# A three-term attention kernel on one core: out transposes in two banks, out products in one, and the weighing ahead of the scores

## The chip, the core and the metric

The kernel runs on one core of one Trainium2 chip. Its engines have one instruction stream each and meet through semaphores: TensorE multiplies (PE in the rows, PEld for its weight loads), VectorE (DVE) and ScalarE (ACT) read and write its results in PSUM, GpSimd (POOL) works in SBUF, and SyncE (SP) issues most transfers. The metric is the time of one execution on the device in microseconds.

## The reference

Two layers, each an attention and a feed-forward part, each part followed by a residual add and a layer norm, on activations of 2 x 1024 x 256. The change is in the first attention:

```python
qkv = hidden_states @ Wqkv_w.T + Wqkv_b            # H = 16, KV = 8, D = 128
q = q.reshape(B, S, H // 2, 2, D); k = k.reshape(B, S, KV // 2, 2, D)
v = v.reshape(B, S, KV // 2, 2 * D)                # k, v repeated twice over the heads
p1 = softmax(causal(q[..., 0] @ k[..., 0] * scale))
p2 = softmax(causal(q[..., 1] @ k[..., 1] * scale))
p = p1 - lam * p2
o = p @ v
o = o * rsqrt(mean(o * o) + EPS) * subln_w * (1 - LAMBDA_INIT)
return o.reshape(B, S, H * D) @ out_w.T + out_b
```

Behind it come a gated feed-forward part with a Walsh-Hadamard transform, a second attention with 16 heads of 16, and a mixture of eight experts with a shared one. They stay as they are.

## The kernel before

Every matrix product is made of three (`pass3`, lines 412 to 414): each operand is split into a high and a low part, and high x high, high x low and low x high are summed in PSUM. ScalarE makes the high part, VectorE or GpSimd the low one.

The first attention runs in passes, one for each batch (2) and key/value group (4), `attn0_group(b, g, out, last)`, written once for each engine. A pass has 16 steps: two heads of eight query tiles of 128 rows. Query tile i sees i + 1 blocks of 128 keys, so a step's work grows from one block to eight and starts again at step 8; the last pass of a batch takes the tiles of its second head in another order (`ORDER_LAST`). Three things run in a staggered way, with `TURN_LAG` 3 and `WEIGH_LAG` 4. In step s:

- scores of tile s (`scores`), two maps, into `ps[0]` and `ps[1]`; VectorE adds the mask and takes the row maximum of each (L1826), ScalarE the exponential with its sum (L1432);
- `mix(s - 1)`: VectorE makes the reciprocal of the sums and the coefficient of the second map (L1790, L1792), and GpSimd scales the second map and adds it to the first (L2301, L2304);
- `transpose_p(s - 3)`: TensorE turns the mixed weights into `ps[2]` (L929), ScalarE copies the high part (`high`, L1414), VectorE subtracts it for the low part (`low`, L1798);
- `weigh_values(s - 4)`: TensorE multiplies by the values into the first half of `ps[3]`, VectorE scales into `O` (`output`, L1803), ScalarE squares that for the norm (`squares`, L1419).

In steps 0 to 5 the values of the pass are projected (`project0`, `v_tiles`), biased on VectorE (L1830) and split on ScalarE and GpSimd. In passes 1 to 3 of a batch, the group before is projected out in steps 6 and 8 to 11 (`out0`, `project_out`): GpSimd normalises a tile of `O` into one of two buffers `On` (L2290), in an order written out by step (`ON_STEPS`: tiles 3 and 4 in step 8, 5 and 6 in step 9, 7 in step 10), ahead of the step's mixing; TensorE turns it (`out_transpose`, L857), ScalarE and VectorE split it (L1380, L1743), TensorE multiplies by the out weights (`out_product`), and VectorE adds the product to the residual `X` (L1785). In steps 8 to 11 there are two such tiles, one ahead of the step's weighing (`late` 0) and one behind it (`late` 1). The last group of a batch is projected out behind its pass (`attn0_out`, where the calls have `alone`).

The order on each engine is the order in which this code is written; each waits at its own semaphores, so an instruction that waits holds back everything behind it on its engine. PSUM has eight banks of 512 columns: `ring` names the four of `ps[0]` and `ps[1]`, which the maxima read; a tile of up to four blocks uses only the first half of each pair.

## Time and profile before

| | |
|---|---|
| median of 3 runs | 1613.2 us (1611.1 to 1613.23) |
| the profiled execution | 1612.6 us, its span 1610.8 |
| granted TensorE clock over the span | 0.993 |
| TensorE busy, weight loads | 95%, 82% |
| VectorE, ScalarE, GpSimd busy | 66%, 59%, 42% |
| chain that ended last | TensorE 66%, VectorE 13%, ScalarE 11% |

A busy share is of the whole span, and TensorE's matmuls overlap each other with ends that are modelled. The eight passes of the first attention lie from about 28 to 415 us and from 821 to 1210 us, some 100 us each. Times in rows are microseconds from the span's start; a row in order of time has its start, its duration, the engine, the line, the operation with its output and inputs, and in brackets the idle time of its engine just before it and who ended that. A row of VectorE with `nmax` on the left alone reads out the maximum that the row before it took.

### The profile page before, as it was taken

The page shows a single profiled execution, that of the slowest core. Times are in us where ns is not written, and L with a number is a line of the kernel's source. Part 1 is how long each engine was busy: PE and PEld are TensorE (multiplying, and loading weights), DVE is VectorE, ACT ScalarE, POOL GpSimd, SP SyncE. Part 2 cuts the span into 40 slices and gives each one's busy share as a digit, 9 for nine tenths or more (in the row PEclk, how much of TensorE's full clock was granted, in tenths as well). Part 3 has the DMA queues.
Part 4 walks back from the last instruction along what each step waited for, and adds up shares of the span by engine and source line. Part 5 has one row for each costly group of instructions (what it writes and reads, how often), then busy time and mean ns, then how long its engine had stood idle before and what let it go on. Part 6 is the DMA issues. An engine that isn't in the chain of part 4 may idle for free.

```text
span 1610.8 us, 30995 instructions
## 1 busy us (share of the span) xinstructions
PE 1523.2 (95%) x10518; PEld 1313.2 (82%) x10518; DVE 1061.8 (66%) x2843; ACT 943.9 (59%) x2062; POOL 683.5 (42%) x626
## 2 busy tenths in 40 slices
PE   8899999999899999999998999999989999998996
PEld 7888889888888677678887888888888877776885
DVE  7757666676645787574687676666756377884756
ACT  5666566565544577643666666656664346775453
POOL 1637546565561100343545474554854420031642
PEclk9999999999999999999999999999999999999998
DMA  4110000002120432024220200000022123322143
GB/s 135 34 67 4 15 27 3 16 27 90 40 71 10 73 56 53 31 105 138 103 83 14 79 5 14 30 13 26 5 90 70 42 40 59 61 62 88 62 136 112
DMA packets 48198, 88.04 MB, mean 55 GB/s; under 512 B 9601, under 2 KB 30481, under 8 KB 46929
## 3 DMA queue, kind: packets, MB, share of 16 engines
q1 hardware_dynamic: 43552, 75.28, 16.2%
q0 software_dynamic: 3744, 10.26, 1.8%
q8 instruction: 76, 1.25, 0.3%
q10 hardware_dynamic: 768, 0.79, 0.2%
q14 instruction: 58, 0.47, 0.1%
HBM read 60.18 MB, written 19.76 MB: 50 GB/s over the span
## 4 chain that ended last, share of the span: by engine, by line
PE 66%; DVE 13%; ACT 11%; issue 7%; POOL 1%; DMA 1%; ACTq 0%; DVEq 0%; SPq 0%
PE ps L412 16%; PE ps L414 15%; PE ps L413 15%; PE ps L1206 5%; PE ps L1223 4%; PE ps L1166 4%; DVE E L1826 4%; ACT E L1432 4%; ACT PT_h L1414 2%; PE ps L929 2%; PE ps L857 1%; PE ps L1202 1%; ACT sq_junk L1419 1%; POOL xs L2417 1%; PE ps L1184 1%
## 5 line engine op out<-in xcount | busy, mean ns | idle before, releaser
L1432 ACT ACTIVATE E<-E,nmax 128x128 f32<-128x128 f32 (+7 forms) x256 | 197.6, 773 | 184.5 <-DVE nmax L1826 183.9
L2301 POOL TENSOR_SCALAR E<-E,mixc 128x128 f32<-128x128 f32 (+7 forms) x128 | 96.2, 752 | 290.9 <-DVE mixc L1792 290.8
L1595 ACT ACTIVATE PT<-ps 128x512 f32<-128x512 f32 x288 | 154.8, 601 | 58.6 <-PE ps L1206 56.7
L412 PE MATMUL ps<-V_h,PT_h 128*128 128x256 f32 x576 | 166.6, 289 | 5.9 <-DVE O L1803 5.9
L414 PE MATMUL ps<-V_h,PT_l 128*128 128x256 f32 x576 | 163.6, 284 | 0.0
L413 PE MATMUL ps<-V_l,PT_h 128*128 128x256 f32 x576 | 163.5, 284 | 0.0
L412 PE MATMUL ps<-K_h,Q_h 128*128 128x512 f32 (+3 forms) x384 | 141.8, 369 | 9.9 <-DVE nmax L1826 4.5
L1798 DVE TENSOR_TENSOR PT_l<-ps,PT_h 128x128 fp32r<-128x128 f32 (+7 forms) x128 | 96.8, 757 | 68.4 <-ACT PT_h L1414 67.6
L2041 DVE CUSTOM_DVE_ANT_0 masked<-ps,causal 128x128 bf16<-128x128 f32 (+3 forms) x256 | 111.0, 486 | 39.2 <-PE ps L1166 37.6
L414 PE MATMUL ps<-K_h,Q_l 128*128 128x512 f32 (+3 forms) x384 | 133.2, 347 | 0.0
L413 PE MATMUL ps<-K_l,Q_h 128*128 128x512 f32 (+3 forms) x384 | 133.2, 347 | 0.0
L1826 DVE CUSTOM_DVE_ANT_1 E<-ps,causal 128x768 f32<-128x768 f32 (+3 forms) x128 | 125.9, 1017 | 5.7 <-PE ps L414 4.8
L412 PEld LDWEIGHTS ps<-V_h,PT_h 128*128 128x128 f32 x576 | 110.2, 191 | 9.7 <-issue 8.5
L1166 PE MATMUL ps<-KS,QS 128*128 128x512 f32 (+3 forms) x384 | 112.2, 372 | 1.9 <-DVE nmax_part L2041 0.7
L1206 PE MATMUL ps<-QS,KS 128*128 128x512 f32 (+3 forms) x384 | 112.0, 361 | 0.0
L413 PEld LDWEIGHTS ps<-V_l,PT_h 128*128 128x128 f32 x576 | 110.3, 192 | 1.0
L2304 POOL TENSOR_TENSOR E<-E,E 128x384 f32<-128x384 f32 (+3 forms) x80 | 108.3, 1353 | 6.7
L414 PEld LDWEIGHTS ps<-V_h,PT_l 128*128 128x128 f32 x576 | 110.4, 192 | 0.0
L412 PE MATMUL ps<-XT_h,Fw_h 128*128 128x512 f32 x256 | 102.5, 400 | 5.4 <-DVE XT_l L1681 3.0
L414 PE MATMUL ps<-XT_h,Fw_l 128*128 128x512 f32 x256 | 101.3, 396 | 0.0
L1414 ACT CAST PT_h<-ps 128x128 fp32r<-128x128 f32 (+7 forms) x128 | 80.5, 629 | 35.1 <-PE ps L929 34.5
L413 PE MATMUL ps<-XT_l,Fw_h 128*128 128x512 f32 x256 | 100.9, 394 | 0.0
(268 smaller groups left out, 4616.4 us busy)
## 6 DMA issues: line engine op xcount, KB each, us to landing
Wa_raw<-in_wa SPq DMA_DIRECT2D x8, 1024.0 KB, 5.0
Fw_raw<-in_fa SPq DMA_DIRECT2D x32, 256.0 KB, 2.8
E_raw<-in_fe SPq DMA_DIRECT2D x8, 768.0 KB, 7.3
xs<-in_xs SPq DMA_DIRECT2D x2, 2967.0 KB, 12.1
Wa_raw<-in_wo SPq DMA_DIRECT2D x8, 512.0 KB, 3.5
yg<-ys SPq DMA_DIRECT2D x8, 512.0 KB, 6.0
xg<-xs SPq DMA_DIRECT2D x6, 645.0 KB, 8.5
KS<-QK_h SPq DMA_DIRECT2D x56, 64.0 KB
```

The source lines that it names most:

```text
L412: nc.tensor.matmul(out, a_h, b_h, start=start, stop=False, **kw)
L413: nc.tensor.matmul(out, a_h, b_l, start=False, stop=False, **kw)
L414: return nc.tensor.matmul(out, a_l, b_h, start=False, stop=stop, **kw)
L1166: mm = nc.tensor.matmul(bank1(j % RING1)[:, at:at + z - a], QS[:, 2 * (p % Q_PAIRS) + n, tile(i)], KS[:, p % K_PAIRS, a:z], start=at == 0, ...
L1206: mm = nc.tensor.matmul(bank[:, at:at + z - a], KS[:, p % K_PAIRS, tile(kb)], QS[:, 2 * (p % Q_PAIRS) + n, a:z], start=not diagonal and k ...
L1414: nc.scalar.copy(PT_h[n % 2][:, 0:w], ps[2][:, 0:w]).then_inc(pt_hi, 1)
L1432: nc.scalar.activation(e[:, 0:w], e[:, 0:w], ACT.Exp, scale=-1.0, bias=nmax[:, s % 4, m:m + 1], accum_out=lsum[:, s % 4, m:m + 1]).then_in ...
L1595: nc.scalar.activation(PT[:, at:at + HALF], bank1(RING1 + n % RING1), ACT.Exp, scale=SCALE1).then_inc(t_used, 1)
L1798: nc.vector.tensor_tensor(PT_l[n % 2][:, 0:w], ps[2][:, 0:w], PT_h[n % 2][:, 0:w].bitcast(F32), ALU.subtract).then_inc(pt_lo, 1)
L1826: nc.vector.tensor_tensor_reduce(out=negated, in0=scores, in1=added, scale=-1.0, scalar=3e38, op0=ALU.add, op1=ALU.min, accum_out=nmax[:, ...
L2041: ins = nc.vector.tensor_tensor_reduce(out=masked[:, j % RING1, cols], in0=scores, in1=causal[:, CAUSAL - (z - a):], scale=-1.0, scalar=3e ...
L2304: nc.gpsimd.tensor_tensor(e1, e1, e2, ALU.add).then_inc(p_ready, 1)
```

## The change

Four things in the first attention:

- Out transposes within a pass go to two banks in turns: odd tiles to the second half of `ps[1]`, even ones to the second half of `ps[3]` as before. A transpose waits until the low part of the tile two before it is made, not one before. The first odd one also waits for the second maximum of step 7, which reads that bank.
- Out products within a pass all go to one bank, the second half of `ps[0]`; each waits until the one before is added.
- On TensorE the weighing (and the transposes and product with `late` 0) stands ahead of the step's scores from step 4 on, as it did in step 8 alone.
- On VectorE, from step 4 on, the row of a step is low part, bias of values, out projection, output, mix, maxima. Before, it was mix, low part, maxima, bias, out projection, output (and in step 8 mix, low part, out projection, output, maxima). On ScalarE the out projection's copy stands ahead of both exponentials, not between them.

Behind the passes (`alone`) the banks stay as they were. GpSimd's order and the transfers are the same.

```diff
+    def y_bank0(t, alone):
+        return ring[t % 2 * 2 + 1 if alone else 1][:, 0:HID]
+
     def out_bank(t, alone):
-        return ring[0] if alone and t % 2 else ps[3][:, HALF:]
+        return ring[0 if alone else 3] if t % 2 else ps[3][:, HALF:]
...
         def out_transpose(it, t, alone=False):
             pe.wait_ge(on_done, NT * it + t + 1)
-            if t >= (2 if alone else 1):
-                pe.wait_ge(ot_lo, NT * it + t - (1 if alone else 0))
+            if t >= 2:
+                pe.wait_ge(ot_lo, NT * it + t - 1)
...
                     if kind == "t":
+                        if t == 1:
+                            pe.wait_ge(nmax_ready[1], STEPS0 * it + NT)
                         out_transpose(it - 1, t)
                     else:
-                        if t >= 2:
-                            pe.wait_ge(y_added, 3 * NT * b + NT * (g - 1) + t - 1)
-                        elif t == 0:
+                        if t >= 1:
+                            pe.wait_ge(y_added, 3 * NT * b + NT * (g - 1) + t)
+                        else:
                             pe.wait_ge(nmax_ready[0], STEPS0 * it + NT)
                         out_product(it - 1, t)
...
-                if s != NT:
+                if s < WEIGH_LAG:
                     scores(s)
                 for t in v_tiles(s) if s else ():
                     project0(it, UNITS0 + t)
                 project_out(s, 0)
                 if s >= WEIGH_LAG:
                     weigh_values(s - WEIGH_LAG)
-                if s == NT:
                     scores(s)
                 project_out(s, 1)
...
-                if s == NT:
-                    project_out(s, 0)
+                project_out(s, 0)
                 for m, e in ((0, E1[s % E1_RING]), (1, E2[s % 2])):
-                    if m == 1 and s != NT:
-                        project_out(s, 0)
                     act.wait_ge(nmax_ready[m], STEPS0 * it + s + 1)
...
             for s in range(STEPS0):
-                if s >= 1:
-                    mix(s - 1)
...
                 if s >= TURN_LAG:
                     low(s - TURN_LAG)
-                if s == NT:
-                    project_out(s, 0)
+                for t in v_tiles(s) if s >= WEIGH_LAG else ():
+                    bias_values(t)
+                project_out(s, 0)
+                if s >= WEIGH_LAG:
                     output(s - WEIGH_LAG)
+                if s >= 1:
+                    mix(s - 1)
                 for m, e in ((0, E1[s % E1_RING]), (1, E2[s % 2])):
...
-                for t in v_tiles(s):
-                    dve.wait_ge(pj_mm, UNITS_IT * it + UNITS0 + t + 1)
...
-                if s != NT:
-                    project_out(s, 0)
-                    if s >= WEIGH_LAG:
-                        output(s - WEIGH_LAG)
+                for t in v_tiles(s) if s < WEIGH_LAG else ():
+                    bias_values(t)
                 project_out(s, 1)
```

VectorE in a step with seven blocks of scores (the last pass of the first batch), before: `rsum` and `mixc` are the mix, `PT_l` the low part, `E` and `nmax` the two maxima, `O` the output.

```order
L1803 TENSOR_SCALAR O<-ps,rsum 128x256 [waits pv_done]
L1790 RECIPROCAL rsum<-lsum 128x2 [waits exp_done1]
L1792 TENSOR_SCALAR mixc<-rsum,lsum,neglam 128x1 [waits rsum_ready]
L1798 TENSOR_TENSOR PT_l<-ps,PT_h 128x512 [waits pt_hi]
L1826 ISA E_2,nmax<-ps,causal 128x896 [waits s_ready0]
L1826 ISA nmax 128x1
L1826 ISA E_0,nmax<-ps,causal 128x896 [waits p_ready,s_ready1]
L1826 ISA nmax 128x1
```

The same stretch now:

```order
L1800 TENSOR_TENSOR PT_l<-ps,PT_h 128x512 [waits pt_hi]
L1810 TENSOR_SCALAR O<-ps,rsum 128x256 [waits pv_done]
L1792 RECIPROCAL rsum<-lsum 128x2 [waits exp_done1]
L1794 TENSOR_SCALAR mixc<-rsum,lsum,neglam 128x1 [waits rsum_ready]
L1835 ISA E_2,nmax<-ps,causal 128x896 [waits s_ready0]
L1835 ISA nmax 128x1
L1835 ISA E_0,nmax<-ps,causal 128x896 [waits p_ready,s_ready1]
L1835 ISA nmax 128x1
```

The low part comes first now, and the output and the mix stand between it and the maxima; before, both stood ahead of the low part.

TensorE at the start of step 8 in a pass with an out projection, before: `ident,E` turns the weights, `ident,On` an out tile, `Wo,OT` begins the first product.

```order
L929 MATMUL ps<-ident_r,E_2 128x128 [waits p_ready,pt_lo]
L929 MATMUL ps<-ident_r,E_2 128x128 x5
L853 REGISTER_ALU
L857 MATMUL ps<-ident_r,On 128x128 [waits ot_lo,on_done]
L857 MATMUL ps<-ident_r,On 128x128 x3
L893 REGISTER_ALU
L864 REGISTER_ALU [waits nmax_ready0]
L412 MATMUL ps<-Wo_h,OT_h 128x256 [waits ot_lo,wo_lo]
```

The same place now:

```order
L935 MATMUL ps<-ident_r,E_2 128x128 [waits p_ready,pt_lo]
L935 MATMUL ps<-ident_r,E_2 128x128 x5
L893 REGISTER_ALU
L857 REGISTER_ALU [waits nmax_ready1]
L861 MATMUL ps<-ident_r,On 128x128 [waits on_done]
L861 MATMUL ps<-ident_r,On 128x128 x3
L868 REGISTER_ALU [waits nmax_ready0]
L412 MATMUL ps<-Wo_h,OT_h 128x256 [waits ot_lo,wo_lo]
```

The out transpose has a wait for the second maximum ahead of it and none for the low part of the tile before it.

## Rows read from the trace of the kernel before

**Rows 1.** The page, busy time of each engine with its share of the span
```profile
PE 1523.2 (95%) x10518; PEld 1313.2 (82%) x10518; DVE 1061.8 (66%) x2843; ACT 943.9 (59%) x2062; POOL 683.5 (42%) x626
```

**Rows 2.** VectorE in order of time, steps 14 and 15: start, duration, instruction, idle before
```profile
296.31 1.09 DVE L1826 CUSTOM_DVE_ANT_1 E<-ps,causal 128x896 f32<-128x896 f32 x1
...
297.32 0.48 DVE L1803 TENSOR_SCALAR O<-ps,rsum 128x256 f32 x1
298.62 0.17 DVE L1790 RECIPROCAL rsum<-lsum 128x2 f32<-128x2 f32 x1 [0.82 <-ACT E L1432]
...
299.60 0.82 DVE L1798 TENSOR_TENSOR PT_l<-ps,PT_h 128x640 fp32r<-128x640 f32 x1 [0.50 <-ACT PT_h L1414]
300.34 1.21 DVE L1826 CUSTOM_DVE_ANT_1 E<-ps,causal 128x1024 f32<-128x1024 f32 x1
```

**Rows 3.** ScalarE in order of time, the same stretch
```profile
297.47 1.03 ACT L1432 ACTIVATE E<-E,nmax 128x896 f32<-128x896 f32 x1
...
298.50 0.40 ACT L1419 ACTIVATE sq_junk<-O 128x256 bf16 x1
...
298.89 0.67 ACT L1414 CAST PT_h<-ps 128x640 fp32r<-128x640 f32 x1
```

**Rows 4.** TensorE in order of time, an out transpose and scores that waited
```profile
258.46 0.30 PE L857 MATMUL ps<-ident_r,On 128*128 128x128 f32 x1 [0.90 <-DVE OT_l L1743]
...
296.45 0.50 PE L412 MATMUL ps<-K_h,Q_h 128*128 128x512 f32 x1 [0.24 <-DVE nmax L1826]
```

**Rows 5.** VectorE in order of time, steps 5, 8 and 12
```profile
243.47 0.42 DVE L1830 TENSOR_TENSOR O<-ps,bva 128x256 f32 x1
243.81 0.48 DVE L1803 TENSOR_SCALAR O<-ps,rsum 128x256 f32 x1
...
258.56 0.47 DVE L1803 TENSOR_SCALAR O<-ps,rsum 128x256 f32 x1
258.95 0.28 DVE L1826 CUSTOM_DVE_ANT_0 E<-ps,causal 128x128 f32<-128x128 f32 x1
...
285.17 0.15 DVE L1790 RECIPROCAL rsum<-lsum 128x2 f32<-128x2 f32 x1
...
285.55 0.41 DVE L1798 TENSOR_TENSOR PT_l<-ps,PT_h 128x256 fp32r<-128x256 f32 x1
```

**Rows 6.** TensorE's first out transpose of step 8; VectorE's second maximum of step 7
```profile
252.85 0.27 PE L857 MATMUL ps<-ident_r,On 128*128 128x128 f32 x1
...
253.13 1.22 DVE L1826 CUSTOM_DVE_ANT_1 E<-ps,causal 128x1024 f32<-128x1024 f32 x1
```

**Rows 7.** VectorE's mixing coefficient of step 7, then GpSimd in order of time
```profile
255.88 0.28 DVE L1792 TENSOR_SCALAR mixc<-rsum,lsum,neglam 128x1 f32<-128x1 f32 x1
...
259.86 2.05 POOL L2290 TENSOR_TENSOR On<-O,orstd 128x512 f32<-128x512 f32 x2
262.63 0.37 POOL L2301 TENSOR_SCALAR E<-E,mixc 128x128 f32<-128x128 f32 x1 [0.72 <-DVE mixc L1792]
263.09 0.46 POOL L2304 TENSOR_TENSOR E<-E,E 128x128 f32<-128x128 f32 x1
263.51 1.29 POOL L2267 TENSOR_TENSOR Wa_l<-Wa_raw,Wa_h 128x512 fp32r<-128x512 f32 x1
```

**Rows 8.** TensorE in order of time, steps 8 and 9
```profile
254.97 0.30 PE L412 MATMUL ps<-V_h,PT_h 128*128 128x256 f32 x1
...
256.78 0.22 PE L412 MATMUL ps<-K_h,Q_h 128*128 128x128 f32 x1
...
258.84 0.36 PE L412 MATMUL ps<-Wo_h,OT_h 128*128 128x256 f32 x1
...
260.35 0.27 PE L929 MATMUL ps<-ident_r,E 128*128 128x128 f32 x1
```

**Rows 9.** TensorE in order of time, first pass, a weighing that waited
```profile
56.51 0.36 PE L412 MATMUL ps<-V_h,PT_h 128*128 128x256 f32 x1 [1.83 <-DVE O L1803]
```

**Rows 10.** One stretch: us, busy of each engine (x instructions), PEclk, DMA share, GB/s
```profile
57.17:60.58 3.41, 3.41 (x19) 3.41 (x18) 2.18 (x6) 1.20 (x5) 2.57 (x2) 0.50 0.00 0
```

More of the change, by code:

```diff
@@ L859, in out_transpose, with out_product @@
             mm.then_inc(ot_ps, 1)
-        def out_product(it, t):
+        def out_product(it, t, alone=False):
             if t == 0:
@@ L866, in out_product @@
             for c in range(4):
-                mm = pass3(pe, ring[t % 2 * 2 + 1][:, 0:HID], OT_h[t % 2][:, c, :], OT_l[t % 2][:, c, :], Wo_h[:, c, :],
+                mm = pass3(pe, y_bank0(t, alone), OT_h[t % 2][:, c, :], OT_l[t % 2][:, c, :], Wo_h[:, c, :],
                            Wo_l[:, c, :], c == 0, c == 3)
@@ L971, in attn0_out @@
                     keep_clock(ring[2], 6)
-                out_product(it, t)
+                out_product(it, t, True)
         def gate_up(b, s):
@@ L1784, in project_out @@
                         dve.wait_ge(y_mm, NT * (it - 1) + t + 1)
-                        nc.vector.tensor_tensor(X[:, t, 0:HID], ring[t % 2 * 2 + 1][:, 0:HID], X[:, t, 0:HID],
+                        nc.vector.tensor_tensor(X[:, t, 0:HID], y_bank0(t, False), X[:, t, 0:HID],
                                                 ALU.add).then_inc(y_added, 1)
@@ L1799, in low, with bias_values @@
                                         ALU.subtract).then_inc(pt_lo, 1)
+            def bias_values(t):
+                dve.wait_ge(pj_mm, UNITS_IT * it + UNITS0 + t + 1)
+                nc.vector.tensor_tensor(O[:, t, bass.ds(g % 2 * 2 + 1, 1), :], v_bank(t).unsqueeze(1),
+                                        bva[:].unsqueeze(1), ALU.add).then_inc(pj_dve, 1)
             def output(n):
@@ L1827, in attn0_group @@
                                                    op1=ALU.min, accum_out=nmax[:, s % 4, m:m + 1]).then_inc(nmax_ready[m], 1)
-                for t in v_tiles(s):
-                    dve.wait_ge(pj_mm, UNITS_IT * it + UNITS0 + t + 1)
-                    nc.vector.tensor_tensor(O[:, t, bass.ds(g % 2 * 2 + 1, 1), :], v_bank(t).unsqueeze(1),
-                                            bva[:].unsqueeze(1), ALU.add).then_inc(pj_dve, 1)
-                if s != NT:
-                    project_out(s, 0)
-                    if s >= WEIGH_LAG:
-                        output(s - WEIGH_LAG)
+                for t in v_tiles(s) if s < WEIGH_LAG else ():
+                    bias_values(t)
                 project_out(s, 1)
@@ L1873, in next_tile @@
                 dve.wait_ge(y_mm, NT * it + t + 1)
-            add_norm(b, 0, next_tile, lambda t: residual(b, 0, ORDER_LAST[t], ring[t % 2 * 2 + 1][:, 0:HID]),
+            add_norm(b, 0, next_tile, lambda t: residual(b, 0, ORDER_LAST[t], y_bank0(t, True)),
                      ORDER_LAST)
```

## The prediction, made before the changed kernel ran

> **What bounds the kernel now.** I read the page's busy line first, then one pass of the first attention in order of time, engine by engine (VectorE, ScalarE, TensorE, GpSimd), and last the view of a stretch for the clock. TensorE is busy 95% of the span [rows 1], so little can be gained, and the question is what could open new gaps. The change touches only the eight passes of the first attention (two batches of four key/value groups). I read the third pass of the first batch, some 227.6 to 330.7 us; times below are in it, and step s is one of its 16 steps.
>
> Each step has a loop without TensorE in it: the second row maximum of step s-1 on VectorE; the second exponential (s-1) on ScalarE; squares; the high part of the turned weights (s-3); back on VectorE their low part; the two maxima of step s. VectorE executes in order, ScalarE too, so whatever stands between low part and maxima lengthens this loop. In step 15 the reader sees the loop closed without slack: the maximum of step 14 ends at 297.40, the exponential starts at 297.47, squares at 298.50, high part at 298.89, low part at 299.60, and the next maximum at 300.34, before the low part's end at 300.42 [rows 2, 3]. TensorE had begun its scores before that, behind those of step 14 that start at 296.45 [rows 4]. From 297.40 to 299.60 VectorE waits 2.2 us for ScalarE and does two things in it for nothing: the output of step 11 (297.32) and the mixing coefficient (298.62) [rows 2].
>
> TensorE is coupled to the loop: the scores that start at 296.45 wait for the first maximum of the step before, after a gap of 0.24 [rows 4].
>
> **The change part by part.**
>
> *Output and mix behind the low part.* From step 4 on the row is now: low part, (bias), output, mix, maxima. Output and mix leave the 2.2 us in which they were hidden and stand where nothing hides them. The output takes its place for 0.39 us (258.56 to 258.95), the mix for 0.38 (285.17 to 285.55), starts to next starts [rows 5]: 0.77 us per step. In steps 4 and 5 the bias of the values comes ahead of the maxima as well, 0.34 (243.47 to 243.81) [rows 5]. In step 8 the output stood ahead of the maxima already, so only 0.38. Out-projection copies move on both engines in steps 6 and 7; ScalarE's leaves the space between the exponentials while VectorE's comes ahead of the maxima, one of each, and I let them cancel (bounds 0.6 either way). Sum until the maxima of step 8: 1.11 + 1.11 + 0.77 + 0.77 + 0.38 = 4.1 us.
>
> TensorE's own order hardly helps. Transposes, scores and weighing follow each other round and round in both orders; but scores to the next transposes have lost the weighing between them, and those transposes need the low part.
>
> *First out transpose of step 8.* It now writes the second half of the bank pair that the second maximum of step 7 reads, so it waits for it. Before, TensorE had started it at 252.85 while that maximum ran from 253.13 to 254.35 [rows 6]. With 3.8 us of delay in the loop (4.1 less step 8's 0.38) and 0.1 to cross over it starts at 254.35 + 3.8 + 0.1 = 258.2: 5.4 us late. Behind it stand the product, the weighing and the scores of step 8.
>
> *Two out-transpose banks.* The gap at 258.46 [rows 4] has its twin in step 9: these two go. From start to start it is 1.1 us (scores of one block from 256.78, 0.6 long [rows 8], to 258.46); two of them and some 0.1 for smaller waits beside them make 2.3 us per pass.
>
> *Mix behind the output, and so behind the weighing.* GpSimd normalises the out tile that the next out transpose needs only behind its own mixing. Before, the coefficient of step 7 was ready at 256.16 and the tiles of step 8's list started at 259.86, 3.7 later, 1.03 each [rows 7]. Now the coefficient follows the output of the weighing of step 4, and that weighing's end: 1.81 us of weighing (254.97 to 256.78) [rows 8], 0.3 taken until its end is seen, 0.39 for the output, 0.45 for the coefficient. So the out transpose of step 9 can't start before 1.81 + 1.14 + 3.7 + 1.03 + 0.1 = 7.8 us from the start of the weighing. TensorE's own work in between is the weighing 1.81, scores 0.6, the transposes 0.4, the product 1.5 (258.84 to 260.35), and transposes 0.8 [rows 8]: 5.0. A gap of 2.8. In step 10 the tile stands behind the weighing of step 5, 1.14 as above, the mixing of 128 columns 0.9 (262.63 to 263.51), a weight split 1.3 [rows 7], and itself 1.03 and 0.1: 4.5, against scores, transposes, product and transposes of TensorE, 0.7 + 0.4 + 1.5 + 0.8 = 3.4: a gap of 1.1. In step 11 the mixing is 256 wide, 0.4 longer by estimate, and only one block is transposed: 4.9 against 1.1 + 0.4 + 1.5 + 0.1 = 3.1, a gap of 1.8. Here the order of before had the mix ahead of everything, so none of it showed.
>
> *Products in one bank.* A product waits until the one before is added. Between two products stand always a weighing, or transposes and scores, except that late adds bite in steps 10 to 12: 0.3 us in all. Bounds: 0, and about 0.85 for each of seven products (0.41 for the add and 0.44 to cross over twice), 6 us per pass. I take 0.3, as TensorE has over a microsecond between most of them.
>
> *Sum of one pass with an out projection.* At the scores of step 12: 5.4 - 2.3 + 2.8 + 1.1 + 1.8 + 0.3 = 9.1 late. Then the loop decides again, steps 12 to 15 add 4 x 0.77 = 3.1, and the next group's projection waits for the first maximum of step 15: 12.2 us. Six passes: 73.
>
> *The two first passes* have no out projection. Steps 4 to 15 give 12 x 0.77 + 0.7 = 9.9, less some 2 where the maxima wait for scores or VectorE has sums of its own: 8 each, 16. A wait of 1.83 us at 56.51, for the output, goes there [rows 9], but the loop is the later one, so that buys nothing.
>
> *Clock.* In the stretch 57.17 to 60.58, right behind that gap of 1.83, the granted clock is 0.50 [rows 10], the lower level of 1.2 GHz. The new gaps of 2 to 3 us are of that length. One such stretch costs half of 3.41, 1.7 us, and it lies on the path (weighing, output, mix). Bounds: none, and two in each of six passes, 20 us. I take one in each: 10.
>
> Sum: 73 + 16 + 10 = 99 us on the profiled execution of 1612.6 (span 1610.8), which is 0.6 under the median: 1712 us.
>
> **A rule weighed.** The Trainium skill (page Perfetto Trace Analysis, "Identifying the Most-Contended Engine") has the engine with the highest occupancy decide, and its gaps removed first. By that rule VectorE at 66% and ScalarE at 59% have room, the moved operations cost nothing, and only the gaps on TensorE count; the row at 300.34, which starts inside the low part's last 0.08 us [rows 2], speaks against it. The same page ("Optimizing Tensor Performance", Matmuls) wants independent groups of matmuls to rotate through banks, which favours the transposes and speaks against the products.
>
> **The rivals.**
> 1. *Faster.* VectorE's moved operations find room, and only TensorE's gaps go: 2.3 us in six passes, and the two waits for the output with their half clock, 1.8 + 1.7 each: 14 + 7 = 21, so 1592. It decides once the low part is done 0.77 us ahead of the scores. For it: TensorE's 95%. Against: the closed loop [rows 2, 3]. This is what the first rule of the skill makes of it.
> 2. *The loop alone.* Out tiles are ready in time, and the new wait at step 8 is absorbed: 4.1 + 3.1 - 2.3 = 4.9 in six passes, 29, and 16: 1658. Against it: the lists on GpSimd, where the mixing stands ahead of the tiles.
> 3. *The products serialise* at the upper bound: 36 more, 1748. For it: seven adds per pass on a VectorE that is late itself. Against: what stands between the products. The second rule of the skill points this way.
> 4. *Gains and losses cancel*: the loop bites only in a fifth of its steps, 1613.
>
> **How the numbers follow.** Forecast 0.69, rival 1 0.07, rival 2 0.12, rival 3 0.09, rival 4 0.03. The range leaves out rivals 1 and 4 and part of 3, and with the clock's and the copies' bounds becomes 1655 to 1742. By sign (0.2% is about what a measurement can tell): faster 0.07, same 0.03, slower 0.90.
>
> **What would show it.** In the new profile a low part should be followed by output, mix and maximum without idle time, and the wait of VectorE for the high part should grow from some 0.5 to 1.5 us and more per step. From the end of step 14's second maximum to the start of step 15's first, 2.94 us before (297.40 to 300.34), it should be about 3.7. TensorE should stand before the first out transpose of step 8 for the maximum, and before those of steps 9, 10 and 11 for GpSimd; the gaps ahead of the scores in steps 13 to 15 should move to the transposes and grow. TensorE's busy share should fall to about 90%. I am wrong if a step's maxima still start at the end of the low part, or if a pass with an out projection comes out no longer than before.

## The result and the profile after

The changed kernel takes 1723.8 us (median of 8 runs, 1721.7 to 1727.2) against 1612.9 before (8 runs, 1611.1 to 1613.8): a ratio of 1.069 [1.068, 1.070]. Slower by 111 us was measured, 99 was forecast (1712, range 1655 to 1742). The profiled execution took 1727.9 us with a span of 1726.1, which is 115.3 longer than the span of before.

The page after, busy time of each engine with its share, to be held against [rows 1]:

```profile
PE 1556.5 (90%) x10518; PEld 1335.7 (77%) x10518; DVE 1061.2 (61%) x2843; ACT 942.0 (55%) x2062; POOL 686.8 (40%) x626
```

VectorE, ScalarE and GpSimd have the busy time of before. TensorE has the same 10518 matmuls and 33.3 us more busy time: some of them ran at the lower clock. The rest of the 115 us is waiting. The groups of TensorE that wait (line, operation, names, count, busy and mean ns, idle before them and its releaser):

```profile
L935 PE MATMUL ps<-ident_r,E 128*128 128x128 f32 x576 | 90.0, 285 | 62.4 <-DVE PT_l L1800 62.2
L861 PE MATMUL ps<-ident_r,On 128*128 128x128 f32 x256 | 43.0, 294 | 46.5 <-POOL On L2293 30.9 <-DVE nmax L1835 13.5 <-ACT On L1393 2.2
L412 PE MATMUL ps<-V_h,PT_h 128*128 128x256 f32 x576 | 173.2, 301 | 2.7 <-DVE O L1810 2.7
```

The same groups before:

```profile
L929 PE MATMUL ps<-ident_r,E 128*128 128x128 f32 x576 | 85.1, 275 | 11.2 <-DVE PT_l L1798 11.1
L857 PE MATMUL ps<-ident_r,On 128*128 128x128 f32 x256 | 39.0, 275 | 12.8 <-DVE OT_l L1743 10.1 <-ACT On L1388 2.7
L412 PE MATMUL ps<-V_h,PT_h 128*128 128x256 f32 x576 | 166.6, 289 | 5.9 <-DVE O L1803 5.9
```

The transposes of the weights wait 62.4 us for the low part (11.2 before), the out transposes 46.5 (12.8 before), of which 30.9 for GpSimd's tiles and 13.5 for a maximum.

The loop in the third pass, steps 14 and 15, VectorE in order of time; it answers to [rows 2]:

```profile
337.40 1.08 DVE L1835 CUSTOM_DVE_ANT_1 E<-ps,causal 128x896 f32<-128x896 f32 x1
...
340.69 0.82 DVE L1800 TENSOR_TENSOR PT_l<-ps,PT_h 128x640 fp32r<-128x640 f32 x1 [2.19 <-ACT PT_h L1419]
341.43 0.47 DVE L1810 TENSOR_SCALAR O<-ps,rsum 128x256 f32 x1
341.82 0.15 DVE L1792 RECIPROCAL rsum<-lsum 128x2 f32<-128x2 f32 x1
342.01 0.27 DVE L1794 TENSOR_SCALAR mixc<-rsum,lsum,neglam 128x1 f32<-128x1 f32 x1
342.33 1.22 DVE L1835 CUSTOM_DVE_ANT_1 E<-ps,causal 128x1024 f32<-128x1024 f32 x1
```

and TensorE a moment later, at the next transposes:

```profile
341.57 0.66 PE L935 MATMUL ps<-ident_r,E 128*128 128x128 f32 x4 [0.88 <-DVE PT_l L1800]
```

The 2.2 us in which output and mix were hidden are now empty (2.19 before the low part, 0.50 before the change), and both stand between low part and maximum with no idle time. From the end of the second maximum (338.48) to the next first maximum (342.33) are 3.85 us, where [rows 2] gave 2.94 and the forecast said about 3.7.

The out transposes of steps 8, 9, 10 and 11 of the same pass:

```profile
286.75 1.11 PE L861 MATMUL ps<-ident_r,On 128*128 128x128 f32 x4 [2.27 <-DVE nmax L1835]
297.96 0.66 PE L861 MATMUL ps<-ident_r,On 128*128 128x128 f32 x4 [2.55 <-POOL On L2293]
306.60 0.65 PE L861 MATMUL ps<-ident_r,On 128*128 128x128 f32 x4 [0.95 <-POOL On L2293]
315.98 0.66 PE L861 MATMUL ps<-ident_r,On 128*128 128x128 f32 x4 [1.72 <-POOL On L2293]
```

The three waits for GpSimd were forecast at 2.8, 1.1 and 1.8; they are 2.55, 0.95 and 1.72.

### The profile page after: what moved, and what is told of

Same layout as the page of the kernel before. It is cut to its first block, busy times and chain, and to the rows that moved or that the text cites. A ratio compares the mean times of both kernels' runs of the same rounds, so it can differ in the third digit from the quotient of the medians.

```text
span 1726.1 us, 31005 instructions
## 1 busy us (share of the span) xinstructions
PE 1556.5 (90%) x10518; PEld 1335.7 (77%) x10518; DVE 1061.2 (61%) x2843; ACT 942.0 (55%) x2062; POOL 686.8 (40%) x626
## 4 chain that ended last, share of the span: by engine, by line
PE 55%; DVE 16%; ACT 12%; issue 11%; POOL 3%; DMA 1%; SPq 1%; ACTq 0%; DVEq 0%; POOLq 0%
PE ps L412 13%; PE ps L414 12%; PE ps L413 12%; ACT E L1434 6%; PE ps L1211 4%; PE ps L1228 4%; PE ps L1171 4%; DVE PT_l L1800 2%; DVE O L1810 2%; ACT PT_h L1419 2%; DVE E L1835 2%; PE ps L861 1%; ACT sq_junk L1424 1%; PE ps L1207 1%; POOL On L2293 1%
## 5 line engine op out<-in xcount | busy, mean ns | idle before, releaser
L412 PE MATMUL ps<-V_h,PT_h 128*128 128x256 f32 x576 | 173.2, 301 | 2.7 <-DVE O L1810 2.7
L935 PE MATMUL ps<-ident_r,E 128*128 128x128 f32 x576 | 90.0, 285 | 62.4 <-DVE PT_l L1800 62.2
L412 PE MATMUL ps<-K_h,Q_h 128*128 128x512 f32 (+3 forms) x384 | 137.0, 357 | 3.8 <-DVE Q_l L1733 1.6
L935 PEld LDWEIGHTS ps<-ident_r,E 128*128 128x128 f32 x576 | 65.6, 144 | 82.2 <-DVE PT_l L1800 73.8
L412 PEld LDWEIGHTS ps<-V_h,PT_h 128*128 128x128 f32 x576 | 114.7, 199 | 6.2 <-issue 5.1
L413 PEld LDWEIGHTS ps<-V_l,PT_h 128*128 128x128 f32 x576 | 114.1, 198 | 0.5
L1810 DVE TENSOR_SCALAR O<-ps,rsum 128x256 f32<-128x256 f32 (+1 forms) x128 | 61.2, 478 | 67.4 <-PE ps L414 66.7
```

The costliest lines, as they stand in the source:

```text
L412: nc.tensor.matmul(out, a_h, b_h, start=start, stop=False, **kw)
L413: nc.tensor.matmul(out, a_h, b_l, start=False, stop=False, **kw)
L935: mm = nc.tensor.transpose(ps[2][:, tile(kb)], E1[n % E1_RING][:, tile(kb)], ident[:])
```

## The experiments

Two theories stood at the start. A: what is put behind the low part lengthens the loop by its own time, and the mix behind the weighing makes GpSimd's tiles late. Its rivals: B, the weighing ahead of the scores on TensorE costs by itself; C, the exchange of banks costs. All times are medians; each ratio is to the kernel before, run beside it.

| run | what it is | us | ratio, 95% interval |
|---|---|---|---|
| e1 | changed, mix at the head of the step | 1659.6 | 1.030 [1.028, 1.033] |
| e2 | changed, output behind the maxima | 1693.7 | 1.050 [1.048, 1.052] |
| e3 | changed, both | 1659.8 | 1.029 [1.028, 1.031] |
| e4 | before, banks alone | 1611.3 | 0.9994 [0.9984, 1.0003] |
| e5 | e4, the two banks swapped | 1612.0 | 0.9996 [0.9987, 1.0005] |
| e6 | changed, the two banks swapped | 1722.9 | 1.067 [1.065, 1.069] |
| e7 | changed, gaps filled with matmuls | 1709.3 | 1.060 [1.058, 1.062] |
| e8 | before, order alone | 1722.7 | 1.067 [1.066, 1.069] |
| e9 | before, squares moved | 1589.2 | 0.985 [0.984, 0.986] |
| e10 | e5, squares and weight split moved | 1598.3 | 0.991 [0.990, 0.992] |
| e11 | changed, squares moved | 1699.3 | 1.053 [1.052, 1.055] |
| e12 | e9, weight split moved in two passes | 1587.5 | 0.984 [0.983, 0.985] |

The second table is worked out from the traces: by how much the second maximum of a step of the third pass ends later than before, counted from the first maximum of its pass, in us. In steps 9 to 11 the weighings of six to eight blocks now stand ahead of the scores, so the maxima come later there and catch up in step 12; the other columns tell the loss.

| step | 4 | 7 | 8 | 9 | 11 | 12 | 15 |
|---|---|---|---|---|---|---|---|
| changed | 1.60 | 4.42 | 6.33 | 10.83 | 15.92 | 11.61 | 14.17 |
| e8 order alone | 1.59 | 4.41 | 4.85 | 10.79 | 15.88 | 11.56 | 14.12 |
| e7 filled | 1.59 | 4.41 | 4.84 | 9.37 | 14.48 | 10.17 | 12.73 |
| e1 mix first | 0.78 | 2.40 | 2.40 | 4.45 | 8.60 | 3.85 | 5.05 |
| e2 output last | 1.20 | 4.99 | 5.03 | 10.64 | 14.79 | 10.03 | 12.48 |
| e3 both | 0.40 | 2.13 | 2.12 | 4.02 | 8.19 | 3.43 | 5.87 |
| e4 banks alone | 0.00 | -0.01 | 0.01 | -0.01 | -0.15 | -0.15 | -0.16 |
| e9 squares | -0.01 | -0.80 | -1.17 | -1.58 | -1.59 | -1.59 | -2.76 |
| e11 changed, squares | 1.59 | 3.89 | 5.81 | 10.31 | 15.40 | 10.69 | 12.04 |

**Run e1, the mix back at the head of the step.**

```
                 if s >= 1:
+                    mix(s - 1)
                 if s >= TURN_LAG:
                     low(s - TURN_LAG)
 ...
                     output(s - WEIGH_LAG)
-                if s >= 1:
-                    mix(s - 1)
```

> The changed kernel with one thing undone: on VectorE the mix of step s-1 stands at the head of the step again, ahead of the low part. Theory A (each operation behind the low part lengthens the loop of VectorE and ScalarE by its own time, and the mix behind the weighing makes GpSimd's out tiles late in steps 9 to 11): the loop keeps 0.39 us a step and the bias, the gaps of steps 9 to 11 go; 3.4 us for each of six passes, 4 for each of the two first, 28 in all on 1613: 1641 us, between 1630 and 1660, and TensorE no longer waits for GpSimd before the out transposes of steps 9 to 11. Rival B (the weighing ahead of the scores on TensorE is what costs): the mix's place is worth at most 10 us, over 1700. Rival C (the bank exchange costs): over 1690.

Measured 1659.6, at the upper end of A's range and 30 us or more from what B and C gave. The mix's place alone carries 64 of the 111 us, with what it does to the clock: of 71.7 us at half clock in the changed kernel's trace 23.9 are left. (With the output behind the maxima the same move is worth 34 us, e2 against e3 below.) From step 12 to 15 the pass loses 0.40 us a step (3.85 to 5.05), the output's 0.39, where the changed kernel loses 0.85. No group of the out transposes waits for GpSimd any more:

```profile
L861 PE MATMUL ps<-ident_r,On 128*128 128x128 f32 x256 | 40.0, 280 | 13.8 <-DVE nmax L1835 11.1 <-ACT On L1393 2.7
L412 PE MATMUL ps<-Wo_h,OT_h 128*128 128x256 f32 x256 | 78.9, 308 | 8.6 <-DVE X L1787 7.5 <-DVE OT_l L1745 0.8
```

But 47 us remain, 19 more than the 28 that A worked out. A had taken 2.3 us off each pass with an out projection for the stalls of one transpose bank, 14 us in all; runs e4 and e5 show that the banks do not earn this credit in the order of before.

**Run e2, the output behind the maxima, the mix left behind the low part.**

```
                 project_out(s, 0)
-                if s >= WEIGH_LAG:
-                    output(s - WEIGH_LAG)
 ...
+                if s >= WEIGH_LAG:
+                    output(s - WEIGH_LAG)
                 project_out(s, 1)
```

> The changed kernel with one thing undone: on VectorE the output of step s-4 stands behind the maxima of step s again; the mix stays behind the low part. Theory A: the loop keeps 0.38 us a step and the bias; the mix no longer waits for the weighing, but for the low part, about 1.5 us later than at the head of the step, which the gaps of 2.8 us in step 9 hold in part: 3.4 to 5 us for each of six passes and 4 for each of two, so 1641 to 1655. Rival B (the order on TensorE): over 1700. Rival C (banks): over 1690.

**Run e3, both of these edits.**

> The changed kernel with both undone on VectorE: mix at the head of the step, output behind the maxima. TensorE has the new order, the weighing ahead of the scores, and the new banks. Theory A: the loop is what it was but for the bias in steps 4 and 5; two stalls of 1.1 us per pass are gone, the first out transpose of step 8 waits 1.6 us for the second maximum of step 7: 1605 to 1625. Rival B (TensorE's order costs by itself): 1700 or more. Rival C (banks): 1680 or more.

Both came out far above A: 1693.7 and 1659.8. In e2 the out transposes still wait 13.3 us for GpSimd, because the mix is behind the low part, and the weighings 73.9 us for the output. With the mix first, moving the output back as well gains nothing (1659.6 and 1659.8). In e3 TensorE's wait has moved to another place. Its groups, and one place in order of time (first pass, steps 10 and 11, TensorE and VectorE):

```profile
L412 PE MATMUL ps<-V_h,PT_h 128*128 128x256 f32 x576 | 170.5, 296 | 62.4 <-DVE O L1810 62.2
L935 PE MATMUL ps<-ident_r,E 128*128 128x128 f32 x576 | 84.6, 274 | 6.6 <-DVE PT_l L1800 6.6
```

```profile
73.20 0.48 DVE L1810 TENSOR_SCALAR O<-ps,rsum 128x256 f32<-128x256 f32 x1
...
73.83 0.35 PE L412 MATMUL ps<-V_h,PT_h 128*128 128x256 f32 x1 [1.11 <-DVE O L1810]
...
79.28 0.69 DVE L1833 CUSTOM_DVE_ANT_0 E<-ps,causal 128x512 f32<-128x512 f32 x1 [3.73 <-PE ps L414]
```

A weighing may not start before the output of the one before has left its bank. That output stands behind the maxima (73.20), the weighing behind the output (73.83), the scores behind the weighing, and the next maxima behind the scores (79.28, after 3.73 us of waiting). This is a second closed loop, and it exists only because the weighing is ahead of the scores: in the order of before, the step's scores stood ahead of the weighing, so TensorE had work while the output was made, and the same group waited 5.9 us in all. So rival B was half right, though its 1700 was missed too: with the weighing ahead of the scores the output is in a loop wherever VectorE does it, ahead of the maxima through the low part and behind them through the weighing, and about 47 us remained with either place (e1, e3). Theory A, as it was stated, lacked this. A run with TensorE's order alone exchanged was not made.

**Run e4, the banks alone.** The kernel before with the bank lines of the diff and their waits only.

> The kernel before with the exchange of banks alone: out transposes in two banks, out products in one, with the waits this needs; every engine keeps its old order. Theory A: 2.3 us of stalls go in each of six passes, the first out transpose of step 8 comes 1.6 us later, the products wait 0.3: 1608 to 1614. Rival C (the new waits of the banks, for the maximum and for the sum of the product before, carry the change): 1640 or more.

Measured 1611.3, not to be told from the kernel before. The stall of 0.90 us [rows 4] and its twin in step 9 are gone from the third pass, and two other waits stand there:

```profile
253.87 0.65 PE L861 MATMUL ps<-ident_r,On 128*128 128x128 f32 x4 [1.49 <-DVE nmax L1832]
...
266.50 0.39 PE L412 MATMUL ps<-Wo_h,OT_h 128*128 128x256 f32 x1 [0.28 <-DVE X L1791]
```

The first out transpose of step 8 now waits for the maximum, a product for the sum of the one before. A pass gains 0.1 to 0.2 us. Rival C falls.

**Run e5, the kernel of e4 with the two out-transpose banks swapped**, so that the first transpose of step 8 needs no maximum.

```
-        return ring[0 if alone else 3] if t % 2 else ps[3][:, HALF:]
+        if alone:
+            return ring[0] if t % 2 else ps[3][:, HALF:]
+        return ring[3] if t and t % 2 == 0 else ps[3][:, HALF:]
 ...
-                        if t == 1:
-                            pe.wait_ge(nmax_ready[1], STEPS0 * it + NT)
```

> The kernel before with the exchange of banks, but the two out-transpose banks swapped: the out transposes of tiles 0 and 1 and of the odd tiles stay in the old half bank, those of tiles 2, 4 and 6 go to the new one. So the first out transpose of step 8 needs no maximum of step 7, and none of the later ones finds its bank still being read. If the exchange of banks alone came out at no gain because the new wait of 1.70 us before that transpose took the place of the two stalls of 1.06 and 0.94, both stalls now go and only the product's wait of 0.5 stays: some 1.5 us in each of six passes, 1604, between 1601 and 1608. If the loop of VectorE and ScalarE decides these steps anyway, 1611 to 1613.

1612.0: no gain again. No transpose waits in these steps now, and the products do, nearly as long:

```profile
256.10 0.62 PE L863 MATMUL ps<-ident_r,On 128*128 128x128 f32 x4
...
257.39 0.39 PE L412 MATMUL ps<-Wo_h,OT_h 128*128 128x256 f32 x1 [0.68 <-DVE X L1791]
...
265.83 0.39 PE L412 MATMUL ps<-Wo_h,OT_h 128*128 128x256 f32 x1 [0.72 <-DVE X L1791]
```

VectorE takes the low part of a tile and adds the product before it directly one behind the other, so here TensorE waits for the one or the other. One bank more for the transposes at the price of one for the products exchanges one wait for the other.

**Run e6, the same swap in the changed kernel.** The edit is that of e5.

> The changed kernel with the two out-transpose banks swapped in the same way, so that the first out transpose of step 8 does not wait for the second maximum of step 7. Theory A (that wait holds up the weighing and so GpSimd's tiles): the transpose, product and weighing of step 8 come 2 us earlier, the scores then wait for the maxima of step 7 themselves: 12 to 15 us in six passes, and some 10 less of half clock behind the gap of 2.5 us: 1700, between 1692 and 1712. Rival (the wait costs its whole 5.4 us in each pass): 1690 or less. Rival (the loop decides step 8 anyway): 1718 to 1724.

1722.9, the changed kernel's time. Of the wait of 2.27 us before the transpose, 0.80 have gone to the product behind it, which needs the first maximum of step 7 in both orders and both bank plans:

```profile
281.84 0.36 PE L412 MATMUL ps<-Wo_h,OT_h 128*128 128x256 f32 x1 [0.80 <-DVE nmax L1835]
292.60 1.12 PE L863 MATMUL ps<-ident_r,On 128*128 128x128 f32 x4 [2.52 <-POOL On L2293]
```

The maxima of step 8 come 1.5 us earlier than in the changed kernel, and in step 9 nothing of it is left in this pass (10.78 us behind the kernel before against 10.83). A stretch at half clock that begins at 292.4 takes it back: the four transposes at 292.60 take 1.12 us, 0.66 in the changed kernel.

**Run e8, the order alone**, with the banks of before: the diff without its bank lines.

> The kernel before with the new order on all engines, and the old banks: out transposes in one, products in two. Theory A: the loop's 0.77 us a step and the late tiles of GpSimd stay; the first out transpose of step 8 does not wait for a maximum (2 to 2.5 us less per pass, and some half clock), the stalls of one transpose bank hide behind the wait for GpSimd: 1698 to 1712. Rival C (order and banks together make the change, each alone costs little): under 1670. Rival E (the banks take part of the order's cost away, as they were meant to remove stalls): over 1730.

1722.7. With e4 this settles the parts: the order is the whole change, the banks nothing in either order. The clock differs, though: 64.8 us at half clock here, 71.7 in the changed kernel. A's range was missed because it again credited the first transpose with 2 us: the product waits 0.80 of them, the maxima of step 8 are 1.5 earlier than in the changed kernel, and in step 9 that is gone, as in e6, with a stretch at half clock from 292.5 on.

**Run e7, TensorE's gaps filled with matmuls whose results nobody reads.**

```
+        def fill(it, s, n):
+            if n:
+                pe.wait_ge(o_done, STEPS0 * it + s - 4)
+            for _ in range(n):
+                nc.tensor.matmul(ps[3][:, E0:HALF].rearrange("p (k c) -> p k c", c=P), ident_r[:],
+                                 ident_r[:].unsqueeze(1).to_broadcast([P, 2, P]), start=True, stop=True)
 ...
+                        fill(it, s, {1: 9, 3: 10, 5: 3, 7: 6}.get(t, 0))
 ...
+                    if 6 <= s <= 8:
+                        fill(it, s, 3)
 ...
+                    if n == 0:
+                        fill(it, STEPS0, 4)
```

> The changed kernel with matmuls into an unused part of a bank, whose results nobody reads, put into TensorE's gaps: some 1.5 to 2 us of them ahead of the out transposes of steps 8 and 9, about 0.5 to 1 us ahead of those of steps 10 and 11, ahead of the turns of steps 6 to 8 and ahead of the next projection. They wait for the output before the last, which is done by then. It does the same work otherwise. Theory A (the stretches at half clock, 18 against 3 before, stand on the path): most of these stretches go and with them 20 to 30 us: 1694 to 1704. Rival D (the half clock falls into time in which TensorE waits anyway): within 6 us of the changed kernel's 1724.

1709.3, which is 14.5 us less though 264 matmuls were added; A's range of 1694 to 1704 is missed, and 23.9 us at half clock remain of 71.7. Second and third pass of the changed kernel, then of this one (us, busy time of each engine, granted clock, DMA share, GB/s):

```profile
134.60:256.50 121.90, 107.01 (x680) 96.17 (x680) 67.30 (x166) 63.36 (x151) 57.18 (x55) 0.94 0.05 15
256.50:374.00 117.50, 102.77 (x680) 92.38 (x680) 67.12 (x167) 63.24 (x151) 61.43 (x56) 0.99 0.04 15
```

```profile
133.80:250.20 116.40, 105.97 (x721) 95.97 (x721) 67.07 (x169) 63.28 (x152) 57.28 (x55) 1.00 0.05 16
250.20:366.20 116.00, 105.97 (x721) 95.97 (x721) 66.99 (x166) 63.25 (x151) 61.46 (x56) 1.00 0.05 15
```

Two passes of the same program differ by 4.4 us in the changed kernel, with granted clocks of 0.94 and 0.99 (13.7 and 3.4 us at half clock); at 1.00 they take 116.4 and 116.0. The half clock thus stands on the path, and rival D falls. At full clock such a pass is 12.7 us longer than before (116.0 against 103.3).

**Run e9, the kernel before with the squares moved.** If the loop sets the wide steps, something taken out of it must pay in the kernel before as well. The squares stand on ScalarE between the second exponential and the high part [rows 3]; this puts them behind the high part, where ScalarE waits for the maxima.

```
                 if s >= TURN_LAG:
                     high(s - TURN_LAG)
+                if s > WEIGH_LAG:
+                    squares(s - WEIGH_LAG - 1)
 ...
-                if s > WEIGH_LAG:
-                    squares(s - WEIGH_LAG - 1)
                 project_out(s, 1)
```

> The kernel before with one operation moved on ScalarE: the squares of step s-5 stand ahead of the exponentials of step s, behind the high part, and no more between the second exponential and the next high part. ScalarE waits there for the maxima anyway. Theory A (the loop of low part, maxima, exponential, squares, high part sets the wide steps before the change too): the loop is 0.40 us shorter, and TensorE's gaps of 0.4 to 0.6 us ahead of the scores of steps 12 to 15 close: 1.2 to 1.6 us in each of eight passes, 1600 to 1604. Rival F (TensorE at 95% sets the time before the change, and the loop only keeps level with it): 1611 to 1614.

1589.2, better than A by 11 us and faster than both kernels, with as much half clock as before (10.2 us). Rival F falls: TensorE's busy share is 95% here too. VectorE in steps 14 and 15:

```profile
286.86 1.09 DVE L1826 CUSTOM_DVE_ANT_1 E<-ps,causal 128x896 f32<-128x896 f32 x1
...
289.75 0.82 DVE L1798 TENSOR_TENSOR PT_l<-ps,PT_h 128x640 fp32r<-128x640 f32 x1
290.49 1.21 DVE L1826 CUSTOM_DVE_ANT_1 E<-ps,causal 128x1024 f32<-128x1024 f32 x1
```

From the second maximum's end (287.95) to the next maximum are 2.54 us, 0.40 less than in [rows 2], which is the squares' own time [rows 3]. A pass gains 2.76 us: seven steps of 0.39, since the loop sets steps 6 to 9 too, which A had left out.

**Run e11, the same move in the changed kernel.**

> The changed kernel with the same one move on ScalarE: squares ahead of the exponentials. Theory A (what stands in the loop costs its own time in each step that the loop sets): 0.40 us less in eleven steps of the two first passes and in some seven of the six others, where GpSimd sets steps 9 to 11: 9 + 17 us and a few of half clock, 1690 to 1700. Rival G (the weighing ahead of the scores sets the steps, the loop follows it): within 5 us of the changed kernel's 1724.

1699.3, inside A's range: 24.5 us for 0.40 us of ScalarE a step, though ScalarE is busy 55%. Rival G falls. From step 12 to 15 a pass loses 0.45 us a step instead of 0.85.

**Runs e10 and e12.** Run e10 is e5 with the squares moved and, at the same place, ScalarE's split of the next weights:

```
+                if s > WEIGH_LAG:
+                    squares(s - WEIGH_LAG - 1)
+                if s in SPLIT_STEPS:
+                    split_wa(it + 1, SPLIT_STEPS.index(s))
```

> The same, and with it the exchange of banks with the two out-transpose banks swapped, and ScalarE's share of splitting the next weights in steps 8 to 11 (0.6 us each) moved to the same place as the squares. Theory A: as the run without these, and if VectorE and ScalarE are now less late with the out tile's parts, up to 1 us more in each of six passes: 1594 to 1603. Rival F: 1611 to 1614.

1598.3, in A's range but 9 us behind e9. The product of step 8 waits 1.84 us:

```profile
251.35 0.58 PE L412 MATMUL ps<-Wo_h,OT_h 128*128 128x256 f32 x1 [1.84 <-DVE X L1791]
```

ScalarE's split comes ahead of an out tile's high part there, VectorE waits for that part, and the sum that the product needs stands behind it on VectorE. The product waits for that sum only because the products have one bank; in e5, without the split, it waited 0.68. Run e12 has the split early only in the two passes without an out projection, and the banks of before:

> The kernel before with the squares ahead of the exponentials in all passes, and the split of the next weights at the same place in the two first passes alone, which have no out projection; the banks as before. The run with everything moved lost its gain in steps 8 to 11 of the passes with an out projection, where the product stood 2.06 us for the parts of its tile that queue behind the split on ScalarE; in the two first passes it was 1.8 and 1.1 us ahead of the run with the squares alone. Theory A: 3 us less than with the squares alone, 1586, between 1584 and 1588. Rival: the split's place is worth nothing there and the difference came from the profiled execution: 1589 to 1590.

1587.5. It lies where A put it, but its interval overlaps with that of e9 (0.983 to 0.985 and 0.984 to 0.986), so the split's place is not shown to be worth anything. In the profiled executions the two first passes are 1.9 and 1.0 us shorter than in e9, so a small gain stays possible.

## Why the prediction came out as it did

**Right: the loop.** 0.77 us a step was worked out; the maxima of step 7 came 4.4 us late (3.8 forecast), steps 13 to 15 lose 0.85 each. The forecast began at step 4, but in step 3 the mix stands behind the low part already, and the maxima are 0.47 late there; and in step 15 the mix takes 0.51 (341.82 to 342.33), not 0.38. Of the two operations the output is worth 0.40 (e1), and e9 and e11 price the loop from the other side with a third operation on another engine. The Trainium skill (page Perfetto Trace Analysis, "Identifying the Most-Contended Engine") sends the reader to the engine with the highest occupancy, where TensorE is judged by its weight loads (82% here), not by its matmuls. From it the prediction took that VectorE at 66% had room. Here 0.40 us a step on ScalarE at 55% to 59% was worth 24 us, while two stalls removed from TensorE were worth nothing that can be measured (e4, e5). So an engine with room is not one whose operations cost nothing. Nor did TensorE's 95% mean that little could be gained, as the prediction has it: e9 takes 1589 us at the same share.

**Right: the mix behind the weighing.** The three waits for GpSimd came at 2.55, 0.95 and 1.72. From step 8 to step 12 the filled kernel loses 5.3 us (4.84 to 10.17), where the three gaps were forecast at 5.7; in e1, which has the mix first, it is 1.5.

**Wrong: the stalls removed, 2.3 us per pass.** They went, and nothing was won: the products wait in their stead (e5), or the first out transpose and a product (e4). The step that failed is the term of 2.3 us in the sum, and in it the question what is late next behind a removed stall. The product's single bank was asked about (0.3 us, up to 6) apart from the stalls, though both end on the same queue of VectorE. The Trainium skill (page Perfetto Trace Analysis, "Optimizing Tensor Performance", Matmuls) has independent groups rotate through banks so that one is emptied while the next runs. Here a second bank for the transposes was taken from the products; e4 shows no gain in the order of before, and the changed kernel and e8 differ by 1 us in the new one, where waits for GpSimd stand in the place of the stalls.

**Not on the path: the 5.4 us for the first out transpose of step 8.** The transpose waits 2.27 us and starts 6.1 later in its pass than before (30.5 behind the first maximum's start at 256.2, against 24.5 behind 228.4). But what it delays is not what decides. The output of step 8 and the first maximum of step 8 on VectorE, in the changed kernel and then in e7:

```profile
292.29 0.48 DVE L1810 TENSOR_SCALAR O<-ps,rsum 128x256 f32 x1 [1.40 <-PE ps L414]
...
293.09 0.29 DVE L1835 CUSTOM_DVE_ANT_0 E<-ps,causal 128x128 f32<-128x128 f32 x1
```

```profile
284.46 0.47 DVE L1823 TENSOR_SCALAR O<-ps,rsum 128x256 f32 x1
...
285.26 0.29 DVE L1848 CUSTOM_DVE_ANT_0 E<-ps,causal 128x128 f32<-128x128 f32 x1
```

In e7, at full clock, the transpose is as late, and VectorE does not wait for the weighing behind it: the loop sets the maxima of step 8, 4.8 late, as in e8 without the wait (4.85). Only where the wait and a stretch at half clock come together, in the changed kernel, does the output wait 1.40 us for the weighing, and the maxima are 6.3 late. The maxima of step 8 stood behind VectorE's own queue before, later than the scores that they read [rows 5, 8].

The errors lie on opposite sides, and that they nearly cancel is luck. At step 8 the forecast had 5.4, and the maxima are 4.8 late at full clock; from there to step 12 it had 3.7, with the 2.3 for the stalls taken off, and they lose 5.3. Together 9.1 were forecast for the scores of step 12; at full clock these are 9.7 late and its maxima 10.2. Where it had 12.2 for the pass, it is 12.7. The two first passes, forecast at 8 each, are 8.4 and 8.8 longer.

**Too small: the clock, 10 us.** The mechanism was named and its bounds, 0 to 20, hold what e7 gave back, 14.5, though half-clock stretches remained in e7 as well. The trace of the changed kernel has 18 stretches at the lower level, 71.7 us in all, against three and 10.2 before (the one at the very end left out in both). Half of the difference is 31 us, about TensorE's 33.3 us of added busy time; not all of it is on the path.

**Missed altogether: TensorE's order has a price.** The prediction said that this order hardly helps, and put nearly the whole loss on where VectorE does things. Run e3 shows that 47 us stay with mix and output back in their places, through the weighing's wait for the output. The two first passes are 8.4 and 6.0 us longer than before even there, with nothing but the bias left of what the forecast put into the loop. The bias and the out-projection copies stayed where the change put them and were not tried alone, but they can only be a part: the first pass has no out projection and its bias ends in step 5, and from step 7 to step 15 its maxima fall another 5.5 us behind. No rival in the prediction was this one. That the forecast came out near is luck here too: in the changed kernel the output is ahead of the maxima, so that the cost shows up in the loop that was priced.

Of the rivals, the faster one and that of the cancelling gains and losses fall by the result; the loop alone (1658) fails on the 30.9 us for GpSimd; serialised products (1748) fail on the products' group, which has 0.8 us of idle time in all in the changed kernel.

## What to carry to other kernels

Look for the closed loop between engines before looking at the busiest one: an operation in it costs its own time in each round, however idle its engine is, and the cure can be as small as moving one unhurried operation, here the squares, to where its engine waits (1.5% from two lines). An operation that moves ahead of another on an engine that executes in order must be followed to all who wait for what is now behind it: moving the weighing ahead of the scores made the weighing's own wait, for its bank, everybody's. A stall that is removed is only a gain once the next wait on the same path, here the product's, has been looked up.

## What the runs showed of the hardware

Not expected was that of two waits of nearly the same length one is followed by a lower clock and the other is not. The two waits of the third pass shown above, 2.27 us ahead of 286.75 and 2.55 ahead of 297.96, were followed by these stretches of the changed kernel:

```profile
286.70:290.10 3.40, 3.35 (x16) 3.36 (x17) 1.09 (x2) 2.76 (x7) 1.97 (x2) 0.50 0.00 0
297.90:301.30 3.40, 3.34 (x28) 3.34 (x29) 1.93 (x3) 0.59 (x1) 1.01 (x2) 1.00 0.00 0
```

Behind the shorter one the granted clock is 0.50, the lower level of 1.2 GHz, and 16 matmuls fit into the stretch; behind the longer one it is 1.00, 2.4 GHz, and 28 fit. The four transposes at the head of each take 1.11 and 0.66 us. The second pass has the same waits (2.27 and 2.54) and 13.7 us at half clock, the third 3.4, so the length of a wait did not tell which passes would pay. Filling the gaps took the uncertainty away: all four middle passes that were read in e7 took 116.0 to 116.4 us at 1.00.
